# Attention, mixture of experts and Mamba on one core: 39 slot tiles in place of 40 in the expert loops

**Profiler page.** The page is one execution under the profiler, slowest core; times in us unless marked ns, Lnnn a source line. Parts: engine busy times, 40 slices in busy tenths (PEclk is TensorE's granted clock), DMA queues, the critical chain, the costliest instruction groups (busy, mean ns, idle before and its releaser), DMA issues. The chain is left out here.

```text
span 756.3 us, 12992 instructions
## 1 busy us (share of the span) xinstructions
PE 670.0 (89%) x4010; PEld 491.6 (65%) x4010; DVE 646.4 (85%) x1105; ACT 502.3 (66%) x1023; POOL 491.8 (65%) x306
## 2 busy tenths in 40 slices
PE   1898999999799997869998998998999999988785
PEld 0865555556565553447776887787778777768765
DVE  5968877777567656889999999999999999999997
ACT  1665666666444443878879779788788797796453
POOL 1002652000054455076999999999999999999995
PEclk9999999999999998989999999999999999999999
DMA  7900110001222217435525335336146055154000
GB/s 201 293 1 14 39 38 22 0 0 28 59 69 70 71 47 94 123 140 166 124 80 136 108 114 120 91 114 172 38 140 155 32 167 153 67 139 118 1 15 15
DMA packets 43226, 67.56 MB, mean 89 GB/s; under 512 B 6296, under 2 KB 30368, under 8 KB 43168
## 3 DMA queue, kind: packets, MB, share of 16 engines
q1 hardware_dynamic: 31888, 48.42, 20.3%
q0 software_dynamic: 9552, 17.85, 11.6%
q10 hardware_dynamic: 1728, 0.57, 0.3%
HBM read 46.08 MB, written 9.74 MB: 74 GB/s over the span
## 5 line engine op out<-in xcount | busy, mean ns | idle before, releaser
L1709 DVE TENSOR_TENSOR_SCAN xnT_all<-psum,nfT_all 128x1024 f32<-128x1024 f32 x128 | 288.5, 2276 | 0.1
L1259 PEld LDWEIGHTS psum<-W_out,xnT_all 128*128 128x128 f32 x2048 | 237.3, 193 | 56.9 <-issue 54.3
L1259 PE MATMUL psum<-W_out,xnT_all 128*128 128x128 f32 x2048 | 242.7, 277 | 29.5 <-DVE acc L1725 27.4
L1432 ACT ACTIVATE psum<-delta,A 128x511 f32<-128x511 f32 x256 | 165.0, 683 | 59.9 <-DVE xnT_all L1709 59.8
L1239 POOL TENSOR_TENSOR nfT_all<-nf_rows,du 128x1024 f32<-128x1024 f32 x63 | 147.1, 2358 | 24.6 <-DVE nfT_all L1791 24.0
L1239 POOL TENSOR_TENSOR nfT_all<-attn_all,du 128x1024 f32<-128x1024 f32 x64 | 158.2, 2623 | 1.3 <-DVE xnT_all L1709 1.3
L570 POOL DMA_INDIRECT moe_dram<-xnT_all x40 | 38.8, 969 | 121.5 <-ACT xnT_all L826 121.5
L1725 DVE SCALAR_TENSOR_TENSOR acc<-psum,Cc,acc 128x128 f32<-128x128 f32 x284 | 78.0, 339 | 6.1 <-PE psum L1259 6.1
L559 POOL DMA_INDIRECT xs_dram<-nf_rows,pos x32 | 33.2, 1039 | 74.9 <-DVE pos L880 55.6
L1259 PE MATMUL psum<-vo_all,W_taps 128*128 128x512 f32 (+3 forms) x128 | 59.6, 613 | 0.7 <-ACT vo_all L1464 0.7
L1483 ACT ACTIVATE ts<-psum,Cc 128x128 f32<-128x128 f32 x188 | 52.8, 360 | 4.1 <-PE psum L1259 4.1
(11 more groups left out here) (218 smaller groups left out, 1131.8 us busy)
## 6 DMA issues: line engine op xcount, KB each, us to landing
nf_rows<-bt_dram SPq DMA_DIRECT2D x32, 512.0 KB, 4.8
attn_all<-bt_dram SPq DMA_DIRECT2D x32, 512.0 KB, 3.9
delta<-rl POOLq DMA_DIRECT2D x7, 512.0 KB, 7.0
e<-ab POOLq DMA_DIRECT2D x7, 512.0 KB, 5.6
delta<-e POOLq DMA_DIRECT2D x7, 512.0 KB, 6.5
xs_dram<-attn_all SPq DMA_DIRECT2D x4, 645.0 KB, 8.0
xnT_all<-xs_dram SPq DMA_DIRECT2D x40, 64.5 KB
x_all<-in_x_dram SPq DMA_DIRECT2D x8, 256.0 KB, 6.0
```

The source lines that it names most:

```text
L1259: return nc.tensor.matmul(o, l, r, start=start, stop=stop)
L1432: ins = nc.scalar.activation(dA[:, i % RA, k, 1:L], delta[:, p, h, 1:L], ACT.Exp, scale=A[:, h, 2 * q + k:2 * q + k + 1])
L1709: nc.vector.tensor_tensor_scan(hring[:, i % R, :, :].rearrange("p n l -> p (n l)"), dA[:, i % RA, :, :].rearrange("p n l -> p (n l)"), dbx ...
```

**Old kernel.**

| What | Value |
|---|---|
| time, median of 3 runs | 755.07 us (754.77, 755.07, 759.05) |
| span of the profiled execution | 756.3 us |
| TensorE busy (matmul) | 670.0 us (89%) |
| VectorE busy | 646.4 us (85%) |
| ScalarE busy | 502.3 us (66%) |
| GpSimd busy | 491.8 us (65%) |
| first and last scatter of the expert loop | start at 206.7 and 281.0 us |

**Reference program.**

```python
logits = xf @ router_w
top_idx = jnp.argmax(logits, axis=-1)
top_score = jax.nn.sigmoid(jnp.max(logits, axis=-1))

def body(acc, ew):
    g, u, d, e = ew
    w = jnp.where(top_idx == e, top_score, 0.0)[:, None]
    xe = xf * w
    hmid = jax.nn.silu(xe @ g) * (xe @ u)
    return (acc + hmid @ d, None)
routed, _ = jax.lax.scan(body, jnp.zeros_like(xf), (gate_w, up_w, down_w, jnp.arange(E)))
shared = jax.nn.silu(xf @ sh_gate) * (xf @ sh_up) @ sh_down
moe_out = (routed + shared).reshape(b, s, h)
return hidden_states + moe_out
```

**Patch.** The expert loops of all five engines run over TILES = (NT * 128 + NE * 127) // 128 = 39 tiles. The buffers in device memory, the zeroing of the slots, the constants and the table of the tiles' experts keep their 40 entries; the 40th tile is not loaded, computed or scattered. GpSimd's last waits, one for each of the four result buffers, count the scatters that each buffer now has.

```diff
--- before.py
+++ after.py
@@ -27,6 +27,7 @@
     I = t["gate"].shape[2]
     KI = I // P
     SLOT_TILES = NT + NE
+    TILES = (NT * P + NE * (P - 1)) // P
     LN_EPS = 1e-5
     DI = t["W_in"].shape[1]
     KH = DI // P
@@ -543,7 +544,7 @@
                              (wi[:, 2 * HID:3 * HID].rearrange("p (k d) -> p k d", d=D),
                               t["wd"].rearrange("(k p) d -> p k d", p=P))]:
                 sp.dma_start(dst, src).then_inc(s_lw, 16)
-            for u in range(SLOT_TILES - XN):
+            for u in range(TILES - XN):
                 sp.wait_ge(E["xT_ps"], u + 1)
                 sp.wait_ge(s_out[u % UN], 16 * (u // UN + 1))
                 sp.dma_start(xs_t[:, u % XN, :], slots(xs_dram, u + XN)).then_inc(s_in[u % XN], 16)
@@ -564,13 +565,13 @@
                 pool.sem_inc(M[n], 2 * per + (n == "t"))
             pool.sem_inc(s_bst, 16)
             pool.sem_inc(s_o, 16)
-            for u in range(SLOT_TILES):
+            for u in range(TILES):
                 pool.wait_ge(E["y"], u + 1)
                 pool.wait_ge(s_in[u % XN], 16 * (u // XN + 1))
                 pool.indirect_dma_start(moe_dram, bass.IndirectOffsetOnAxis(ap=xs_t[:, u % XN, D:ROW].bitcast(u32), axis=0),
                                         yt[:, u % UN, :], None).then_inc(s_out[u % UN], 16)
             for u in range(UN):
-                pool.wait_ge(s_out[u], 16 * (SLOT_TILES // UN))
+                pool.wait_ge(s_out[u], 16 * ((TILES - u + UN - 1) // UN))
 
         @block.tensor
         def _(pe):
@@ -729,17 +730,17 @@
             turn_x(0)
             turn_x(1)
             up(0)
-            for u in range(SLOT_TILES):
-                if u + 1 < SLOT_TILES:
+            for u in range(TILES):
+                if u + 1 < TILES:
                     up(u + 1)
-                if u + 2 < SLOT_TILES:
+                if u + 2 < TILES:
                     load_expert(u + 2)
-                if u + 2 < SLOT_TILES:
+                if u + 2 < TILES:
                     turn_x(u + 2)
                 if u:
                     dn(u - 1)
                 turn_h(u)
-            dn(SLOT_TILES - 1)
+            dn(TILES - 1)
 
         @block.scalar
         def _(act):
@@ -827,16 +828,16 @@
 
             x_out(0)
             x_out(1)
-            for u in range(SLOT_TILES):
+            for u in range(TILES):
                 if u == 16:
                     act.wait_ge(s_amin, 1)
                     nc.scalar.activation(A[:, :, :], A[:, :, :], ACT.Exp).then_inc(s_aexp, 1)
                 tanh(u)
-                if u + 2 < SLOT_TILES:
+                if u + 2 < TILES:
                     x_out(u + 2)
                 if u:
                     y_out(u - 1)
-            y_out(SLOT_TILES - 1)
+            y_out(TILES - 1)
 
         @block.vector
         def _(dve):
```

**After the run.** The edit hardly moved the run time (-0.39%).

| | runs | median | lowest to highest |
|---|---|---|---|
| before (40 tiles) | 22 | 757.48 us | 753.17 to 761.92 us |
| after (39 tiles) | 22 | 754.32 us | 752.34 to 756.97 us |

The ratio is 0.9961, with a 95% interval of 0.9946 to 0.9977: the kernel became faster by 1.7 to 4.1 us, 3.0 us in the middle. The predicted time was 753.2 us, and the predicted gain 1.9 us.

A forecast was written before the change was run, and what follows sets the result against it. The prediction took the expert loop as a serial pipeline to bound the kernel, with layer 1 waiting for the last scatter. It summed 755.07 - 1.91 = 753.2 us, with a range of 752.0 to 754.9 us.

The forecast's parts named there:

- The main cause: Expert loop: removing one whole pass, all on the path that sets the end, saves 1.91 us.
- A steady pass goes, not a draining one: Expert loop: the draining part stays with 39 tiles, so the pass removed is worth 1.91 us rather than 1.73 us.
- The path behind the last scatter keeps its length: Last scatter's start to first gather stays 3.4 us, then 4.8 us until ScalarE has the first sequence; both only start earlier.
- Layer 1 moves forward as a whole: Layer 1, VectorE busy 431.36 of 450.00 us: its work depends on no clock time of its own and shifts earlier.
- the granted clock of 0.73 in the stretch from 290 to 300 us: TensorE: two more such stretches in layer 1, 1.7 us each, would give 756.6 us; over 1% slower had chance 0.01.
- The starting point: Whole kernel before the change: 755.07 us, from which the forecast subtracted the pass of 1.91 us.

**Why the prediction was right, and where its steps were off.**

**The main cause stands.** The kernel is faster because its last scatter starts one pass of the expert loop earlier, and layer 1 waits for that scatter; between the two profiled executions this is 2.1 us. The forecast was that one pass lies wholly on the path and is worth 1.9 us. From first to last scatter the loop took 74.3 and 74.1 us in two executions with 40 scatters, 72.1, 72.5 and 72.4 us in three with 39, 70.7 and 70.9 us in two with 38, and 81.7 us with 44. From 38 to 44 that is 11.0 / 6 = 1.8 us for a pass. What counts is the scatter: one of the kernels with 38 scatters still did the compute of all 40 tiles, and it timed 0.9945 (0.9922 to 0.9967) of the kernel before. The kernel with 44 tiles timed 1.0096 (1.0062 to 1.0131) of the kernel before. The change measured 0.9961 (0.9946 to 0.9977), a gain of 1.7 to 4.1 us, which holds the forecast 1.9 us; 754.32 us lies in the range of 752.0 to 754.9 us.

**"A steady pass goes, not a draining one" was right in size.** The last three passes of the loop are 1.7 us long with 39 tiles too. The 1.91 us, an average over the whole loop, was slightly high: the average holds passes of 2.0 to 2.3 us in which VectorE also prepares weights of layer 1. Two more kernels, with 40 and with 39 tiles and unused products in TensorE's idle places behind the loop, differ by 1.8 us over the loop and by 2.3 us in their medians (755.69 and 753.40 us), but only by 1.1 us from the first scatter to the first scan of layer 1, as the last scatter of the second one landed later.

**"The path behind the last scatter keeps its length" was off by tenths here, and by more elsewhere.** The first gather is GpSimd's DMA that brings the first sequence of the result into layer 1. From the start of the last scatter to it the kernel before took 3.4 us and the kernel after 3.1 us; seven kernels took 3.0 to 3.5 us. One took 4.6 us, where the compute of all 40 tiles stayed and the 40th scatter alone was left out: there a 16 KB instruction load ran beside the last scatter's data, one packet came late, and GpSimd waited 3.60 us for the landing instead of 2.42 us. The late packet explains about 0.9 of the 1.5 us by which that gather came later than in the kernel after; the rest stays open. Leaving out the 39th scatter as well brought the gather 3.1 us forward. So the way into layer 1 goes through the landing of the last scatter, as forecast, but the time of a landing isn't fixed. The Trainium skill's page Perfetto Trace Analysis says under DMA Instruction — SWDGE (GPSIMD) that such an instruction's record ends when its descriptors are made and not when the data has moved; the trace agrees: in the kernel after, the record of the last scatter ends at 280.38 us, its data moves from 280.9 to 281.1 us, and the gather behind it starts at 282.52 us.

**"Layer 1 moves forward as a whole" held for the scans and failed for their head.** From the first scan to the end all eight profiled executions took 429.4 to 430.2 us. From ScalarE's read of the first gathered sequence to that scan, the head of layer 1, it took 37.2 us at a mean granted clock of 0.86, 35.8 us at 0.95, and 35.0 us at 1.00, when extra products kept TensorE busy in its idle places. The forecast had seen the granted clock of 0.73 in the stretch from 290 to 300 us as a danger alone, worth up to 3.4 us. It went the other way: the clock there was 0.83 after, and the head gave 1.4 us of the 3.6 us between the two profiled executions. Of this, 1.1 us came with the first products of the head, which took 9.54 us before and 8.67 us after. Four later matmul records took 3.60 us at the low level and 1.91 us at the high one, behind 2.19 us of idle time in both kernels, and gave the other 0.3 us. The Trainium skill's page TensorE: Matmul & The Clock Gate says under Part 1: The HAM clock gate, of the start of a kernel, that the number of slow products there differs between runs of the same kernel and isn't to be fitted. No run here is read at its start, but inside the kernel the like is seen: the mean granted clock of 30 executions of the kernel before ran from 0.977 to 0.986.

**The clock is no part of the change, as far as the runs can tell.** Of 30 runs of the kernel before, the 19 with a mean clock of at least 0.985 took 755.5 us in the mean and the 11 under it 758.2 us. Of the 22 runs of the kernel after, 11 and 11, they took 753.5 and 755.8 us. The two sets were timed at different times, but at a like clock the kernels stand 1.9 and 2.4 us apart, and it is 1.9 us that was forecast. There is no sign that the shift makes a good clock likelier: 19 of 30 runs before had it, and 11 of 22 after. The middle of the interval, 3.0 us, is 1.1 us above the pass, and that is less than the interval leaves free; where it came from stays open. So does the timed gain of 38 tiles, 1.1 to 4.3 us under before, where two passes should give 3.8 us.

**The starting point was low.** The three runs before had a median of 755.07 us; larger sets of the same kernel gave 757.48, 756.84 and 757.07 us. The predicted 753.2 us was that base less the pass; 757.48 less 1.9 would have been 755.6 us. So there was some luck in the time itself: the base was 2.4 us low and the gain came out 1.1 us larger than forecast, which partly made up for it. Around 755.6 us, the same range would have begun at 754.4 us, just above the measured 754.32 us.

**What to carry to other kernels.**

When a loop is a chain of engines and the next stage waits for its last result, an empty pass costs its full period. Read that period from the distances of starts ahead of the draining passes and away from side work: here, in the kernel before, the last full passes were 1.87 to 1.93 us apart, the draining ones 1.7 us, those with side work up to 2.3 us, and a pass measured 1.8 us from 38 to 44 tiles. Divide the span at marks that both kernels have and compare the distances: here 2.1 us of 3.6 us lay in the loop, and another 1.4 us in a stretch of identical instructions at another clock. When the next stage waits for a last transfer, leaving that transfer out brings only as much as the new last one lands earlier: here it landed beside an instruction load, and 0.6 us were left of 1.7 us.

**What was not expected of the hardware.**

- With one instruction load of 16 KB beside the last scatter, a packet of it came late by about 1 us (data at 281 us, the last packet near 281.9 us, GpSimd released 3.60 us after the end of the record instead of 2.42 us). In four other traces the load ran beside the last scatter but one, which had the late packet instead.
- Behind idle places of 2 to 3 us TensorE's clock was at its low level in some executions and not in others of the same schedule. Against a head of layer 1 of 35.0 us at clock 1.00 it cost 0.8 us (clock 0.95) or 2.2 us (0.86).
- Filling these places with unused products held the clock at 1.00 through the head, but with 40 tiles the median fell by only 1.2 us, ratio 0.9987 (0.9967 to 1.0007), and with 39 tiles no gain of its own can be seen.
